# Last stage: routing weights of tiles 1 to 7 spread by transfers only, in eight pieces, and routing moved five units earlier

## The chip, the cores and the metric

One core of one Trainium2 chip runs the whole program in one launch. The metric is the device time of that launch in microseconds (us). A run without the profiler gives one time; the profiled execution gives a time of its own and a span from its first to its last instruction. The core's engines are named as in the profile: PE (TensorE, matmul), DVE (VectorE), ACT (ScalarE), POOL (GpSimd) and SP (SyncE), which here only issues transfers.

## The reference, cut to what matters

The program computes two layers on 16 x 256 tokens of width 128; the change is in the last quarter, a mixture of experts with one shared expert:

```python
def _L1_ffn_ref(x, centroids, expert_biases, Ws_up, Ws_down, W_up, W_down):
    TOP_K = 8
    B, S, D, F, E = (2, 128, 128, 64, 64)
    shared = jax.nn.silu(xf @ Ws_up) @ Ws_down
    aff = xf @ centroids.T
    _, idx = jax.lax.top_k(aff + expert_biases, TOP_K)
    w = jax.nn.sigmoid(jnp.take_along_axis(aff, idx, axis=1))
    w = w / (jnp.sum(w, axis=-1, keepdims=True) + 1e-08)
    cw = jnp.zeros((T, E)).at[jnp.arange(T)[:, None], idx].add(w)
    h = jax.nn.silu(jnp.einsum('td,edf->etf', xf, W_up))
    y = jnp.einsum('etf,efd->etd', h, W_down)
    return shared + jnp.einsum('etd,te->td', y, cw)
...
x = x + _L1_ffn_ref(_layernorm(x), ...)
```

The kernel computes all 64 experts for all tokens and multiplies by `cw`, which is zero for the experts that were not chosen.

## The kernel before, in words

The last stage handles the 4096 tokens in 8 tiles of 512 (`TT`). A tile has 33 units (`NU`): unit 0 is the shared expert, units 1 to 32 are pairs of experts, 2 x 64 hidden rows on the 128 partitions. For each unit PE makes `up` (three matmuls of 512 columns, `e_up`: high by high, high by low and low by high parts of weights and tokens, L2478 to L2480). ACT takes the silu (`e_silu`, L1227). DVE multiplies by the routing weight of the unit's two experts, spread over their 64 rows each (`e_h`, L2004). ACT rounds the product to a high part (`e_hi`, L1238), and the rest becomes the low part, on DVE for even units (`e_lo`, L2011) and on POOL for odd ones (L927). PE then adds `down` (three matmuls, `e_down`, L2496 to L2498) to the tile's sum. On PE, `down` of a unit stands four units behind `up` (`LAG = 4`). The order of every engine is written out by hand in the functions `pe_tile`, `act_tile`, `dve_tile`, `pool_tile`; tiles 2 to 5 are a loop of two rounds, the others are written out.

The routing weights of tile t + 1 are made during tile t. The steps of `routing` stand in DVE's program between the units, at the places that the table `STEP_AT` gives: `norm` (the layer norm, L1769), then PE turns the result (`x4_turned`, L2259, after unit `X4_TURN`), ACT copies it (`x4_T`), DVE splits it (`high`, `low`), PE makes the logits (`x4_logits`, L2267, after unit `X4_LOGITS`), and DVE takes the top 8, the sigmoid and the sum, down to `scaled` and `low_weights`. PE turns the weights (`x4_weights`, L2273, after unit `X4_SPREAD`), and ACT copies them from PSUM to `cwT` and `cwS`.

There are two ways from a row of weights to 64 partitions:

- Units 1 to 8 (`NS = 8`): a fourth matmul in `e_up` with a 0/1 matrix `selr` (L2483) writes the spread weights to a PSUM bank, `spread_bank`; silu goes to `sg4` in SBUF.
- Units 9 to 32: SP stores `cwS` to DRAM eight times (`cwd`, L624, eight DMAs of 96 KB), waits until all have landed, and loads it back, each row to eight partitions (`cwB`, L616), in `NPC = 4` pieces of six units, 1536 KB each, into `NBUF = 3` buffers. Silu stays in its PSUM bank, five of which take turns.

SP's program in order, for each tile: the store of the tile before's output (L649, behind a wait for `u_y`), the fourth piece (behind the `e_h` that frees its buffer), then for the next tile the eight stores of weights (behind `d_cw`, ACT's copy) and its first three pieces. PE's unit 0 also waits for `d_cw` of its own tile.

```python
            LAG = 4

            def pe_tile(t, p, before, N, S):
                for u in range(NU):
                    e_up(t, p, u)
                    if u >= LAG:
                        e_down(t, p, u - LAG)
...
                    if u == X4_TURN and N:
                        x4_turned(t + 1, t if before is not None else None)
                    if u == X4_LOGITS and N:
                        x4_logits(t + 1)
                    if u == X4_SPREAD and N:
                        x4_weights(t + 1)
```

Of the kernel before, what the change touches and what calls it, by code (L numbers as in the profile page):

```python
# [54 lines left out]
def bass_two_layers(nc, x, W1, b1, W2, b2, W3, b3, Wr, Wg, Wu, Wd, WkT, WqT, WvT, WuT, kln_w, kln_b, qln_w, qln_b,  # L55
# [32 lines left out]
    with ExitStack() as ctx:  # L88
# [209 lines left out]
        cwT = sb("cwT", [P, 2, TT], F32R)  # L298
# [31 lines left out]
            "blk_xT", "blk_xh", "blk_xl", "blk_gu", "blk_silu", "blk_h", "blk_hT", "blk_hh", "blk_hl", "blk_y", "blk_yb"))  # L330
# [13 lines left out]
        u_up, u_cw, u_sg, u_h, u_hh, u_hl, u_dn, u_oT, u_y, u_T = (sem(n) for n in (  # L344
            "e_up", "e_weight", "e_silu", "e_h", "e_hh", "e_hl", "e_down", "e_outT", "e_y", "e_out_T"))
# [22 lines left out]
        DVE_S, DVE_D, DVE_D1 = 4, 19, 20  # L368
# [59 lines left out]
        def broadcast_unit(u):  # L428

            return u > NS  # L430

        def rows_of_unit(u):

            piece, j = divmod(u - NS - 1, G)
            return piece, piece % NBUF, j

        def rows_loaded(piece, t):

            twice = piece % NBUF + NBUF < NPC
            return 16 * (2 * t + 1 + piece // NBUF if twice else t + 1)  # L440

        def up_bank(u):

            return u % 3 if u <= NS else (u - NS - 1) % 5

        def spread_bank(u):
# [3 lines left out]
        BANKS_USED = [(use, u, bank_(u)) for u in range(NP2 + 1) for use, bank_, there in (  # L450
            ("up", up_bank, True), ("spread", spread_bank, 0 < u <= NS)) if there]

        def wait_bank(eng, t, use, u):

            n = BANKS_USED.index((use, u, up_bank(u) if use == "up" else spread_bank(u)))
            earlier = [(a, v, t) for a, v, k in BANKS_USED[:n] if k == BANKS_USED[n][2]]
# [16 lines left out]
        X4_TURN, X4_LOGITS, X4_SILU, X4_SPREAD = 11, 14, 17, 30  # L473
# [50 lines left out]
        def _(sp_):  # L524
# [89 lines left out]
            def load_rows(t, piece):  # L614

                sp_.dma_start(cwB[:, piece % NBUF, :, :].rearrange("p u t -> p (u t)"),  # L616
                              cwd[t % 2, piece].rearrange("h r x -> (h r) x").unsqueeze(1).broadcast_to(
                                  [2 * CWR, F2 // CWR, G * TT])).then_inc(rows_in[piece % NBUF], 16)

            def spread_rows(t):  # L620

                sp_.wait_ge(d_cw, t + 1)
                for r in range(CWR):
                    sp_.dma_start(cwd[t % 2, :, :, r, :].rearrange("k h x -> (k h) x"), cwS[0:EB, :]).then_inc(rows_out, 16)  # L624
                sp_.wait_ge(rows_out, 16 * CWR * (t + 1))
                for piece in range(NBUF):
                    if t == 0 and piece == 0:
                        sp_.wait_ge(c_PV, 4 * B)
                        sp_.wait_ge(d_const, 2)
                    if t == 0 and piece == 1:  # L630
                        sp_.wait_ge(c_F1, 2 * B)
                    if t == 0 and piece == 2:
                        sp_.wait_ge(c_F5, B)
                    if t > 0:
                        last = max(k for k in range(NPC) if k % NBUF == piece)
                        sp_.wait_ge(u_h, (t - 1) * NP2 + NS + (last + 1) * G)
# [24 lines left out]
        def _(pool):  # L661
# [261 lines left out]
            def pool_tile(t, p, before, N, S):  # L923
                for u in range(1, NU, 2):
# [11 lines left out]
        def _(act):  # L936
# [280 lines left out]
            def e_silu(t, u):  # L1217
# [3 lines left out]
                up = bank[up_bank(u)]  # L1221
# [4 lines left out]
                else:  # L1226
                    act.activation(up if broadcast_unit(u) else sg4[:, u % 3, :], up, ACT.Silu).then_inc(u_sg, 1)  # L1227
# [16 lines left out]
            def act_tile(t, p, before, N, S):  # L1244
                for u in range(NU):
# [11 lines left out]
                    if u == X4_TURN and N:  # L1257
# [1328 lines left out]
```

## Time and profile before

| what | us |
|---|---|
| median of 3 runs | 1032.84 (1029.09, 1032.84, 1033.05) |
| the profiled execution's own time | 1029.95 |
| its span | 1028.1 |
| of it before the last stage's first matmul | 609.96 |
| tiles 0 to 6 of the last stage, start to start | 50.88, 51.31, 52.10, 51.66, 52.18, 51.60, 51.09 |
| tile 7, to the end of the span | 57.32 |
| PE busy in the whole span | 951.3 (93%) |
| DVE, ACT, POOL busy | 823.4 (80%), 701.3 (68%), 478.7 (47%) |

How to read it: a tile starts where PE begins `up` of unit 0 (the one matmul of `shh` with `xh`). Two kinds of length occur. The duration of one matmul of 512 columns is given as 0.39 us, but the next one starts 0.23 us after it, since they are pipelined; what an instruction costs its engine is the distance from its start to the next one's, called its pitch below. DMA share is the mean busy share of the 16 DMA engines in a stretch. A row of the timeline gives start, duration, engine, line, operation, what it writes and reads; in brackets the idle time of the engine ahead of it and what ended it. Rows with PEld, the loading of weights into PE, run beside PE and are left out. SPq stands for a transfer's issue on SP.

### The profile page before, as it was taken

The page shows a single profiled execution, that of the slowest core. Times are in us where ns is not written, and L with a number is a line of the kernel's source. Part 1 is how long each engine was busy: PE and PEld are TensorE (multiplying, and loading weights), DVE is VectorE, ACT ScalarE, POOL GpSimd, SP SyncE. Part 2 cuts the span into 40 slices and gives each one's busy share as a digit, 9 for nine tenths or more (in the row PEclk, how much of TensorE's full clock was granted, in tenths as well). Part 3 has the DMA queues.
Part 4 walks back from the last instruction along what each step waited for, and adds up shares of the span by engine and source line. Part 5 has one row for each costly group of instructions (what it writes and reads, how often), then busy time and mean ns, then how long its engine had stood idle before and what let it go on. Part 6 is the DMA issues. An engine that isn't in the chain of part 4 may idle for free.

```text
span 1028.1 us, 20126 instructions
## 1 busy us (share of the span) xinstructions
PE 951.3 (93%) x6082; PEld 757.1 (74%) x6115; DVE 823.4 (80%) x1938; ACT 701.3 (68%) x1394; POOL 478.7 (47%) x550
## 2 busy tenths in 40 slices
PE   3676998999789999999999979999999999999997
PEld 2554998999567677777767757777777777777786
DVE  6888776777878888888887668888888888797865
ACT  3663554555468777877787667777777778787875
POOL 3278781016456565656544304444444344443443
PEclk9666999999879999999999999999999999999999
DMA  8994332222201100110010019292929293939392
GB/s 258 402 389 155 109 93 61 69 68 66 65 24 29 33 25 22 32 32 22 24 30 12 1 31 207 72 221 67 226 63 219 68 207 77 204 82 206 82 206 63
DMA packets 69155, 110.99 MB, mean 108 GB/s; under 512 B 16783, under 2 KB 54706, under 8 KB 64962
## 3 DMA queue, kind: packets, MB, share of 16 engines
q1 hardware_dynamic: 64080, 100.72, 37.6%
q0 software_dynamic: 4384, 8.99, 2.8%
q8 instruction: 49, 0.80, 0.3%
q14 instruction: 48, 0.39, 0.1%
q10 hardware_dynamic: 594, 0.09, 0.0%
HBM read 70.90 MB, written 38.86 MB: 107 GB/s over the span
## 4 chain that ended last, share of the span: by engine, by line
PE 73%; DVE 14%; ACT 4%; DMA 4%; issue 3%; SPq 1%; POOLq 0%; DVEq 0%; ACTq 0%
PE ps L2496 5%; PE ps L2478 5%; PE ps L2480 5%; PE ps L2479 5%; PE ps L2498 5%; PE ps L2497 5%; DMA cwB<-cwd 3%; PE ps L2199 3%; PE ps L2309 3%; PE ps L2331 3%; DVE nm L1919 3%; PE ps L2303 3%; PE ps L2348 3%; PE ps L2177 2%; PE ps L2178 2%
## 5 line engine op out<-in xcount | busy, mean ns | idle before, releaser
L927 POOL TENSOR_TENSOR hl<-h,hh 128x512 fp32r<-128x512 f32 x128 | 167.5, 1308 | 255.8 <-ACT hh L1238 255.8
L1238 ACT ACTIVATE hh<-h 128x512 fp32r<-128x512 f32 (+1 forms) x264 | 165.4, 626 | 34.5 <-DVE h L2004 31.5
L2004 DVE TENSOR_TENSOR h<-ps,cwB 128x512 f32<-128x512 f32 x192 | 129.9, 682 | 44.3 <-ACT ps L1227 33.3
L1919 DVE TENSOR_REDUCE nm<-ps 128x4 f32<-128x512 f32 (+1 forms) x128 | 116.4, 952 | 38.1 <-PE ps L2331 35.9
L1227 ACT ACTIVATE ps<-ps 128x512 f32<-128x512 f32 x192 | 111.7, 582 | 36.1 <-PE ps L2480 34.7
L2478 PE MATMUL ps<-xh,wh 128*128 128x512 f32 x256 | 103.8, 406 | 0.0
L2496 PE MATMUL ps<-hh,wh 128*128 128x512 f32 x256 | 103.1, 403 | 0.6 <-POOL hl L927 0.6
L2011 DVE TENSOR_TENSOR hl<-h,hh 128x512 fp32r<-128x512 f32 (+1 forms) x136 | 96.2, 707 | 8.8 <-ACT hh L1238 7.6
L2479 PE MATMUL ps<-xl,wh 128*128 128x512 f32 x256 | 100.2, 391 | 0.0
L2498 PE MATMUL ps<-hh,wl 128*128 128x512 f32 x256 | 100.2, 391 | 0.0
L2480 PE MATMUL ps<-xh,wl 128*128 128x512 f32 x256 | 100.2, 391 | 0.0
L2497 PE MATMUL ps<-hl,wh 128*128 128x512 f32 x256 | 100.0, 391 | 0.0
L782 POOL DMA_INDIRECT yg<-ys,gps x64 | 62.9, 983 | 73.3 <-DMA ys<-yb 46.9
L704 POOL DMA_INDIRECT xs<-xo,posi x64 | 67.9, 1060 | 50.1 <-issue 49.8
L1123 ACT ACTIVATE pt<-ps 128x1024 f32<-128x1024 f32 x64 | 65.4, 1021 | 15.9 <-PE ps L2309 15.8
L1610 DVE TENSOR_TENSOR hb<-sg,ps 128x352 f32<-128x352 f32 x72 | 37.5, 521 | 35.1 <-ACT sg L1036 34.7
L1036 ACT ACTIVATE sg<-ps 128x352 f32<-128x352 f32 x72 | 33.3, 463 | 46.8 <-PE ps L2179 46.8
L2496 PEld LDWEIGHTS ps<-hh,wh 128*128 128x128 f32 x256 | 48.0, 188 | 20.0 <-POOL hl L927 7.0
L2199 PE MATMUL ps<-wd,hh 128*128 (+1 forms) x216 | 60.1, 347 | 1.9 <-DVE yb L1630 1.9
L2004 DVE TENSOR_TENSOR h<-sg,ps 128x512 f32<-128x512 f32 x64 | 43.6, 681 | 17.5 <-ACT sg L1227 17.2
L2478 PEld LDWEIGHTS ps<-xh,wh 128*128 128x128 f32 x256 | 48.3, 189 | 11.6 <-ACT sg L1227 2.6
L1227 ACT ACTIVATE sg<-ps 128x512 f32<-128x512 f32 x64 | 38.1, 595 | 27.0 <-PE ps L2480 27.0
(367 smaller groups left out, 2685.2 us busy)
## 6 DMA issues: line engine op xcount, KB each, us to landing
cwB<-cwd SPq DMA_DIRECT2D x32, 1536.0 KB, 15.1
ys<-zfill SPq DMA_DIRECT2D x13, 1536.0 KB, 22.8
cwd<-cwS SPq DMA_DIRECT2D x64, 96.0 KB
xb<-xs SPq DMA_DIRECT2D x72, 64.0 KB, 1.8
ys<-yb SPq DMA_DIRECT2D x72, 64.0 KB, 1.6
x_res<-in_L_attn_x_dram SPq DMA_DIRECT2D x4, 512.0 KB, 6.4
wst<-in_L_ffn_W_up_dram SPq DMA_DIRECT2D x32, 64.0 KB, 2.1
wst<-in_L_ffn_W_down_dram SPq DMA_DIRECT2D x32, 64.0 KB, 1.9
```

The lines of the kernel that those rows point to most:

```text
L927: pool.tensor_tensor(hl4[:, slot(u), :], h4[:, slot(u), :], hh4[:, slot(u), :].bitcast(F32), op=ALU.subtract).then_inc(u_hlp, 1)
L1227: act.activation(up if broadcast_unit(u) else sg4[:, u % 3, :], up, ACT.Silu).then_inc(u_sg, 1)
L1238: act.activation(hh4[r, slot(u), :], h4[r, slot(u), :], ACT.Copy).then_inc(u_hh, 1)
L1919: ins = dve.tensor_reduce(nm[:, u, 4 * g:4 * g + 4], o, axis=AX.X, op=ALU.max, negate=True)
L2004: dve.tensor_tensor(h4[:, slot(u), :], first, second, op=ALU.mult).then_inc(u_h, 1)
L2011: dve.tensor_tensor(hl4[r, slot(u), :], h4[r, slot(u), :], hh4[r, slot(u), :].bitcast(F32), op=ALU.subtract).then_inc(u_hl, 1)
L2478: pe.matmul(o, hi, xh4[:, p, :], start=True, stop=False)
L2479: pe.matmul(o, hi, xl4[:, p, :], start=False, stop=False)
L2480: pe.matmul(o, lo, xh4[:, p, :], start=False, stop=True).then_inc(u_up, 1)
L2496: pe.matmul(o, hi, hh4[r, slot(u), :], start=u == 0, stop=False)
L2497: pe.matmul(o, hi, hl4[r, slot(u), :], start=False, stop=False)
L2498: ins = pe.matmul(o, lo, hh4[r, slot(u), :], start=False, stop=u == NU - 1)
```

## The change

For tiles 1 to 7 the matmul that spreads weights goes away, and units 1 to 32 all take theirs from DRAM, in eight pieces of four units (1024 KB each) and four buffers. Tile 0 still spreads units 1 to 8 by matmul, and loads six pieces. The store to DRAM is four DMAs of 256 KB in place of eight of 96 KB: each DMA reads a row of `cwS` eight times. The routing steps come sooner: `x4_turned` after unit 6 (was 11), `x4_logits` after 13 (14), `x4_weights` after 25 (30); DVE's steps stand at units 1 to 22 (were 6 to 27); the statistics of tile t + 2 move from unit 3 to 24, and POOL's part of them from 5 to 25. The steps that made the high and low parts of the first 16 weights go away in tiles 1 to 7, as does ACT's copy to `cwT`. PE's turned output goes to the bank of its own sum, no longer to bank 6, so `x4_turned` need not wait for the output. SP's program gets, per tile, one late piece ahead of the output's store, three behind it, then the four stores of the next tile's weights and four pieces.

```diff
-        NB = NP2 - NS
-        EP, EB = 2 * NS, 2 * NB
-        HB = 64
+        EP = 2 * NS
+        HB = E2
...
-        NPC, NBUF = 4, 3
-        G = NB // NPC
+        NPC, NBUF = 8, 4
+        G = NP2 // NPC
+        P0 = NS // G
...
-        def broadcast_unit(u):
-
-            return u > NS
+        def spread_unit(t, u):
+
+            return isinstance(t, int) and t == 0 and 0 < u <= NS
+
+        def buffer_of(piece):
+
+            return (piece + P0) % NBUF
...
-        X4_TURN, X4_LOGITS, X4_SILU, X4_SPREAD = 11, 14, 17, 30
+        X4_TURN, X4_COPY, X4_LOGITS, X4_SILU, X4_SPREAD = 6, 7, 13, 15, 25
+
+        STATS_AT = 24
...
-                for r in range(CWR):
-                    sp_.dma_start(cwd[t % 2, :, :, r, :].rearrange("k h x -> (k h) x"), cwS[0:EB, :]).then_inc(rows_out, 16)
-                sp_.wait_ge(rows_out, 16 * CWR * (t + 1))
+                for j in range(G):
+                    sp_.dma_start(cwd[t % 2, :, :, :, j * TT:(j + 1) * TT].rearrange("k h r t -> (k h) r t"),
+                                  cwS[j:HB:G, :].unsqueeze(1).broadcast_to([HB // G, CWR, TT])).then_inc(rows_out, 16)
+                sp_.wait_ge(rows_out, 16 * G * (t + 1))
...
+            def early_pieces(t):
+
+                store_weights(t)
                 for piece in range(NBUF):
...
+                    sp_.wait_ge(u_h, (t - 1) * NP2 + (piece + NBUF + 1) * G)
                     load_rows(t, piece)
 
-            def rows_again(t):
-
-                for piece in range(NBUF, NPC):
-                    sp_.wait_ge(u_h, t * NP2 + NS + (piece - NBUF + 1) * G)
-                    load_rows(t, piece)
-
-            spread_rows(0)
+            def late_piece(t, piece):
+
+                sp_.wait_ge(u_h, t * NP2 + (piece - NBUF + 1) * G)
+                load_rows(t, piece)
+
+            first_pieces()
             for t in range(T // TT):
                 if t > 0:
+                    late_piece(t, NBUF)
                     sp_.wait_ge(u_y, t)
                     sp_.dma_start(out_tok[:, (t - 1) * SUB:t * SUB, :], y4[:, (t - 1) % 2, :, :]).then_inc(o_out[(t - 1) % 2], 16)
-                rows_again(t)
+                for piece in range(NBUF + (1 if t > 0 else P0), NPC):
+                    late_piece(t, piece)
                 if t + 1 < T // TT:
-                    spread_rows(t + 1)
+                    early_pieces(t + 1)
...
-                act.activation(cwT[:, p, :], x4_bank(n)[:, :], ACT.Copy)
+                else:
+                    act.activation(cwT[:, :], x4_bank(n)[:, :], ACT.Copy)
                 act.activation(cwS[:, :], x4_bank(n)[0:HB, :], ACT.Copy).then_inc(d_cw, 1)
...
-            STEP_AT = (6, 12, 13, 15, 15, 16, 17, 18, 19, 20, 21, 22, 23, 24, 24, 25, 26, 27)
+            STEP_AT = (1, 8, 10, 14, 14, 15, 16, 17, 18, 18, 19, 20, 20, 21, 21, 22)
...
-                if u > 0 and not broadcast_unit(u):
+                if spread_unit(t, u):
                     wait_bank(pe, t, "spread", u)
-                    pe.matmul(bank[spread_bank(u)][:, :], selr[:, 2 * u - 2:2 * u, :].rearrange("p e f -> p (e f)"), cwT[:, p, :],
-                              start=True, stop=True).then_inc(u_cw, 1)
+                    pe.matmul(bank[spread_bank(u)][:, :], selr[:, 2 * u - 2:2 * u, :].rearrange("p e f -> p (e f)"), cwT[:, :],
+                              start=True, stop=True).then_inc(gu_r, 1)
```

Three places show how the instructions move. A row has the line, the operation, what it writes and reads, its size and the semaphores it waits for. First PE, at the start of tile 6, `up` of units 1 and 2 with the `down` of the tile before between them; before:

```order
L2478 MATMUL ps<-xh,wh 128x512 [waits e_h]
L2479 MATMUL ps<-xl,wh 128x512
L2480 MATMUL ps<-xh,wl 128x512
L2483 MATMUL ps<-cwT,selr 128x512 [waits e_h]
L2496 MATMUL ps<-hh,wh 128x512 [waits e_hl]
L2497 MATMUL ps<-hl,wh 128x512
L2498 MATMUL ps<-hh,wl 128x512
```

and now:

```order
L2490 MATMUL ps<-xh,wh 128x512 [waits e_h]
L2491 MATMUL ps<-xl,wh 128x512
L2492 MATMUL ps<-xh,wl 128x512
L2508 MATMUL ps<-hh,wh 128x512 [waits e_hl]
L2509 MATMUL ps<-hl,wh 128x512
L2510 MATMUL ps<-hh,wl 128x512
```

The fourth matmul of `up` is gone, here and in units 1 to 8 of each of tiles 1 to 7.

Second SP, one tile in the middle: the eight stores of weights (L624) and what follows until the next stores; before:

```order
L624 DMA cwd<-cwS 8x6x512 [waits r2_done]
L624 DMA cwd<-cwS 8x6x512 x7
L616 DMA cwB<-cwd 128x1x3072 [waits e_h,weight_rows_out]
L616 DMA cwB<-cwd 128x1x3072 [waits e_h] x2
L649 DMA out_dram<-y 128x4x128 [waits e_y]
L616 DMA cwB<-cwd 128x1x3072 [waits e_h]
```

and now:

```order
L633 DMA cwd<-cwS 128x1x512 [waits r2_done]
L633 DMA cwd<-cwS 128x1x512 x3
L625 DMA cwB<-cwd 128x1x2048 [waits e_h,weight_rows_out]
L625 DMA cwB<-cwd 128x1x2048 [waits e_h] x4
L666 DMA out_dram<-y 128x4x128 [waits e_y]
L625 DMA cwB<-cwd 128x1x2048 [waits e_h] x3
```

Five pieces stand ahead of the output's store, where three stood, and three behind it, where one stood; r2_done is `d_cw`, e_h is `u_h`, e_y is `u_y`.

Third DVE, tile 6, the end of the routing steps; before, from unit 24 on:

```order
L1881 TENSOR_SCALAR s<-s 128x4 [waits dve_d]
L1882 RECIPROCAL s<-s 128x4 [waits dve_d]
L2004 TENSOR_TENSOR h<-ps,cwB 128x512 [waits e_hl_pool,e_silu]
L2011 TENSOR_TENSOR hl<-h,hh 128x512 [waits e_hh]
L1814 TENSOR_TENSOR g<-g,s 128x4x16 [waits dve_d]
L1817 TENSOR_TENSOR cs<-g,s 128x4x4x6 x2
L2004 TENSOR_TENSOR h<-ps,cwB 128x512 [waits e_hl,e_silu]
L1887 TENSOR_SCALAR cwh<-g 128x4x16 [waits dve_d]
L2004 TENSOR_TENSOR h<-ps,cwB 128x512 [waits e_hl_pool,weight_rows_in0,e_silu]
L2011 TENSOR_TENSOR hl<-h,hh 128x512 [waits e_hh]
L1822 COPY cs<-cwh 128x4x16 [waits dve_d]
L1823 TENSOR_TENSOR cs<-g,cwh 128x4x16
```

and now, from unit 20 on:

```order
L1824 TENSOR_TENSOR g<-g 128x256 [waits dve_d,r2_exp]
L1892 TENSOR_REDUCE s<-g 128x4 [waits dve_d]
L2015 TENSOR_TENSOR h<-ps,cwB 128x512 [waits e_hl_pool,weight_rows_in3,e_silu]
L2022 TENSOR_TENSOR hl<-h,hh 128x512 [waits e_hh]
L1893 TENSOR_SCALAR s<-s 128x4 [waits dve_d]
L1894 RECIPROCAL s<-s 128x4 [waits dve_d]
L2015 TENSOR_TENSOR h<-ps,cwB 128x512 [waits e_hl,e_silu]
L1835 TENSOR_TENSOR cs<-g,s 128x4x8x4 [waits dve_d]
L1835 TENSOR_TENSOR cs<-g,s 128x4x8x4
```

Two steps share a unit in more places than before, four small steps are gone, and the last one stands at unit 22 in place of 27.

## Rows read from the trace of the kernel before

**Rows 1.** Windows by tile: length, busy PE, PEld, DVE, ACT, POOL, clock, DMA share, GB/s.

```profile
660.84:712.15 51.31, 50.46 (x227) 39.95 (x226) 43.65 (x93) 39.01 (x72) 22.19 (x18) 1.00 0.63 144
919.69:970.78 51.09, 50.39 (x227) 40.04 (x226) 42.51 (x85) 39.10 (x72) 20.98 (x16) 1.00 0.64 145
```

**Rows 2.** Timeline, PE in unit 2 of tile 1: pitch and the spreading matmul.

```profile
664.50 0.39 PE L2483 MATMUL ps<-cwT,selr 128*128 128x512 f32 x1
664.73 0.39 PE L2496 MATMUL ps<-hh,wh 128*128 128x512 f32 x1
```

**Rows 3.** Waits in the last stage: who for whom, total us, times, longest.

```profile
PE ps L2267 <- DVE xl L1780: 6.8, 7, 1.4
```

**Rows 4.** Timeline of tile 7, unit 27, without routing: from up to down.

```profile
1010.73 0.39 PE L2480 MATMUL ps<-xh,wl 128*128 128x512 f32 x1
...
1011.76 0.69 DVE L2004 TENSOR_TENSOR h<-ps,cwB 128x512 f32<-128x512 f32 x1 [0.67 <-ACT ps L1227]
...
1013.00 0.62 ACT L1238 ACTIVATE hh<-h 128x512 fp32r<-128x512 f32 x1
...
1013.81 1.29 POOL L927 TENSOR_TENSOR hl<-h,hh 128x512 fp32r<-128x512 f32 x1 [1.43 <-ACT hh L1238]
...
1016.39 0.39 PE L2496 MATMUL ps<-hh,wh 128*128 128x512 f32 x1
```

**Rows 5.** Timeline of tile 1, unit 26, behind routing steps: up and DVE's product.

```profile
702.04 0.40 PE L2480 MATMUL ps<-xh,wl 128*128 128x512 f32 x1
...
705.48 0.68 DVE L2004 TENSOR_TENSOR h<-ps,cwB 128x512 f32<-128x512 f32 x1
```

**Rows 6.** Timeline of DVE in tile 2: products of units 15 and 28, steps between.

```profile
740.05 0.69 DVE L2004 TENSOR_TENSOR h<-ps,cwB 128x512 f32<-128x512 f32 x1 [2.22 <-ACT ps L1227]
...
758.18 0.68 DVE L1887 TENSOR_SCALAR cwh<-g 128x64 fp32r<-128x64 f32 x1
...
760.23 1.28 DVE L2004 TENSOR_TENSOR h<-ps,cwB 128x512 f32<-128x512 f32 x2
```

**Rows 7.** Timeline of SP from tile 2's weights to tile 3's.

```profile
711.49 5.40 SPq L624 DMA_DIRECT2D cwd<-cwS  x8
719.03 1.85 SPq L616 DMA_DIRECT2D cwB<-cwd  x3
...
737.86 0.53 SPq L616 DMA_DIRECT2D cwB<-cwd  x1
763.59 5.42 SPq L624 DMA_DIRECT2D cwd<-cwS  x8
```

**Rows 8.** Timeline, end of tile 2: weights turned, copied twice, tile 3's start.

```profile
761.05 0.60 PE L2273 MATMUL ps<-ident,cs 128*128 128x128 f32 x4
...
762.99 0.58 ACT L1111 ACTIVATE cwS<-ps 64x512 f32<-64x512 f32 x1
...
764.25 0.40 PE L2478 MATMUL ps<-xh,shh 128*64 128x512 f32 x1
```

**Rows 9.** The tile view of cwB: its 32 loads, issue to landing.

```profile
DMA to landing us min/median/max: 9.6/15.1/23.7
```

**Rows 10.** Windows in tile 1, as rows 1: stores, a piece, the fourth, nothing.

```profile
661.60:667.40 5.80, 5.80 (x27) 4.80 (x26) 4.23 (x7) 4.87 (x10) 2.58 (x2) 1.00 0.43 132
...
676.50:684.00 7.50, 7.50 (x36) 6.04 (x35) 5.67 (x11) 6.18 (x11) 3.69 (x3) 1.00 1.03 222
...
691.00:699.90 8.90, 8.90 (x41) 7.38 (x40) 8.90 (x25) 6.96 (x13) 3.56 (x4) 1.00 0.87 200
699.90:711.40 11.50, 11.50 (x52) 8.71 (x51) 10.76 (x23) 9.27 (x18) 5.43 (x5) 1.00 0.00 1
```

**Rows 11.** Timeline of DVE in tile 2: first product, and norm at unit 6.

```profile
715.47 0.68 DVE L2004 TENSOR_TENSOR h<-sg,ps 128x512 f32<-128x512 f32 x1
...
724.23 2.01 DVE L1769 TENSOR_SCALAR xm<-x_res,mv,rstd 128x128 f32 x4
```

**Rows 12.** The line view of norm in the last stage: ns min/median/max of one.

```profile
L1769 DVE TENSOR_SCALAR xm<-x_res,mv,rstd x28: 332/335/1432, 621.0 to 933.4; 128x128 f32 x16, 128x128 f32<-128x128 f32 x12
```

More of the change, by code:

```diff
@@ L426, in tiles_of, with up_bank, banks_used @@
             tile(last, 1, (last - 1, 0, last // 2), False, False)
[L428 to L430 removed]
+        def spread_unit(t, u):
+            return isinstance(t, int) and t == 0 and 0 < u <= NS
+        def buffer_of(piece):
+            return (piece + P0) % NBUF
         def rows_of_unit(u):
[L434 to L435 removed]
+            piece, j = divmod(u - 1, G)
+            return piece, buffer_of(piece), j
         def rows_loaded(piece, t):
[L439 to L444, printed above, removed]
+            return 16 * (2 * t + piece // NBUF + (1 if buffer_of(piece) < NBUF - P0 else 0))
+        def up_bank(t, u):
+            if isinstance(t, int) and t == 0:
+                return u % 3 if u <= NS else (u - NS - 1) % 5
+            return u % 5
         def spread_bank(u):
             return 3 + u % 2
[L450 to L451 removed]
+        def banks_used(t):
+            return [(use, u, up_bank(t, u) if use == "up" else spread_bank(u)) for u in range(NU) for use in ("up", "spread")
+                    if use == "up" or spread_unit(t, u)]
         def wait_bank(eng, t, use, u):
[L455 to L456 removed]
+            here = banks_used(t)
+            n = next(n for n, (a, v, _) in enumerate(here) if (a, v) == (use, u))
+            earlier = [(a, v, t) for a, v, k in here[:n] if k == here[n][2]]
             if not earlier:
@@ L459, in wait_bank @@
                     return
-                earlier = [(a, v, t - 1) for a, v, k in BANKS_USED if k == BANKS_USED[n][2]]
+                earlier = [(a, v, t - 1) for a, v, k in banks_used(t - 1) if k == here[n][2]]
             a, v, t_of = earlier[-1]
@@ L622, in spread_rows, with store_weights @@
+            def store_weights(t):
                 sp_.wait_ge(d_cw, t + 1)
-                for r in range(CWR):
-                    sp_.dma_start(cwd[t % 2, :, :, r, :].rearrange("k h x -> (k h) x"), cwS[0:EB, :]).then_inc(rows_out, 16)
-                sp_.wait_ge(rows_out, 16 * CWR * (t + 1))
-                for piece in range(NBUF):
[L627 to L636, printed above, removed]
-                    load_rows(t, piece)
@@ L1226, in e_silu @@
                 else:
-                    act.activation(up if broadcast_unit(u) else sg4[:, u % 3, :], up, ACT.Silu).then_inc(u_sg, 1)
+                    act.activation(sg4[:, u % 3, :] if spread_unit(t, u) else up, up, ACT.Silu).then_inc(u_sg, 1)
             def e_hi(t, u):
@@ L2043, in dve_tile @@
                         last_attended(u)
-                    if u == 3 and S:
+                    if u == STATS_AT and S:
                         x4_stats(t + 2, p)
@@ L2252, in _, with x4_turned @@
             pe.wait_ge(c_const, 1)
-            def x4_turned(n, free):
+            def x4_turned(n):
                 pe.wait_ge(d_xn, n + 1)
-                if free is not None:
-                    pe.wait_ge(u_y, free)
+                if not (isinstance(n, int) and n == 0):
+                    pe.wait_ge(d_cw, n)
                 for k in range(SUB):
@@ L2422, in pe_turn @@
                 if i == B - 1:
-                    x4_turned(0, None)
+                    x4_turned(0)
                 values(1)
@@ L2520, in pe_tile @@
                     if u == 7 and before is not None:
-                        out_T(before[0])
+                        out_T(before[0], 1 - p)
                     if u == X4_TURN and N:
-                        x4_turned(t + 1, t if before is not None else None)
+                        x4_turned(t + 1)
                     if u == X4_LOGITS and N:
```

93 lines of the change are left out of this document (47 added, 46 removed).

## The prediction

> **What bounds the kernel now.** I read the windows by tile first [rows 1]: in a tile of 51.3 us PE is busy 50.5 us at a granted clock of 1.00, the level of 2.4 GHz, DVE 43.7, ACT 39.0, and the 16 DMA engines have a share of 0.63. PE sets the pace, so the next thing to read is what PE does and waits for. A 512-column matmul costs PE its pitch, 0.23 us [rows 2], not the 0.39 us of its duration. 33 units of six such matmuls are 198 x 0.2275 = 45.1 us; four groups of small ones (turns of the output, the normed tokens and the weights, some 0.4 each by pitch, 0.60 by duration [rows 8]; the logits, 0.9) 2 us, and eight spreading matmuls 1.8 us. That makes 48.9 us; the other 2 to 3 us of a tile are waits and the short hitches behind a change of shape (some 0.8 us).
>
> The view of waits names the largest: the logits wait for DVE's `low` part, 6.8 us in 7 tiles [rows 3]. The rest comes from DVE. Where no routing step interferes, the product `h` of a unit starts 1.03 us after the start of its last `up` matmul; its low part is finished at 1015.10 and PE wants it at 1016.39, 1.3 us later [rows 4]. ACT's rounding would have waited for the silu ahead of it anyway, about 0.5 us (it starts 1.24 us after `h`, which takes 0.69). So `h` may be late by some 1.8 to 2 us before PE stands. Behind the routing steps of tile 1 the product of unit 26 starts 3.44 us after its `up` [rows 5], 2.4 us late: over that mark. What tile 1 has left for it is 51.3 - 48.9 - 0.8 (hitches) - 1.0 (logits) = 0.6 us.
>
> **The change, part by part.**
>
> *Spreading matmuls.* 7 tiles x 8 = 56 go away. They are on PE, which has no slack: 56 x 0.23 = **-12.9 us**. In their place units 1 to 8 multiply by `cwB`; the product takes 0.68 us from either place [rows 6, 11], so DVE pays nothing.
>
> *Logits.* `low` moves from DVE's unit 13 to 10, the logits from PE's unit 14 to 13. The three units between are 3 x 1.36 = 4.1 us, where DVE's own lateness is 1 to 2 us at most. The wait [rows 3] should go: **-6.8 us**. Nothing else is late next there: `norm` stands at unit 1, its turn on PE at unit 6, five units (6.8 us) behind it.
>
> *DVE's steps, squeezed.* From the product of unit 15 to that of unit 28 DVE never idles, 740.05 to about 760.9 [rows 6]: 20.8 us for 13 units against PE's 13 x 1.36 = 17.7. `h` and half a low part are 0.9 us per unit, 11.7 in all, so the steps are 9 us with their semaphore gaps. Four small steps go, about 1 us (the largest has 0.68 [rows 6]), 8 us stay. Now they stand in units 14 to 22: 9 x 0.9 + 8 = 16.1 us against 9 x 1.36 = 12.3, and DVE ends up to 3.5 us late where it was 2.4 to 2.8. The statistics, 1.4 us, follow at unit 24 before that is worked off. PE loses what exceeds 2 us: 1.4 in place of 0.6. 7 tiles x 0.8 = **+5.6 us**.
>
> *The first piece.* This is the new wait. Unit 1's product now needs piece 0, and DVE stands in order, so `norm` and all that follows stands behind it. The chain starts at PE's turn of the weights after unit 25. Before: turn at 761.05, two copies, stores issued at 763.59 [rows 7, 8], 2.5 us. Now one copy (0.5 us less), but DVE is later there: 2.3. Eight stores took 5.40 us to issue and 2.1 more to be complete [rows 7]; four take 2.7 + 2.1 = 4.8, a little more perhaps since each is 256 KB. A piece of 1536 KB took 9.6 us from issue to landing when nothing was ahead [rows 9], of which 1573 kB at 222 GB/s [rows 10] are 7.1; 1024 KB take 4.7 + 2.5 = 7.2. Sum: 14.3 us after the turn. PE gets from there to the next tile in 0.46 + 7 x 1.36 = 10.0 us, and DVE wants unit 1's product 3.3 us into the tile (715.47 against 712.15) [rows 11, 1]. So the piece comes 14.3 - 13.3 = 1.0 us late. Behind it stands `norm`: 2.0 us in the loop's tiles 2 to 5 [rows 11], about 1.1 in the others (four of 0.34, overlapped; only the loop has the long one) [rows 12]. In the loop tiles the product of unit 2 then starts about 7.5 us into the tile, 3.3 late; its low part is ready at 9.8, PE wants it at 8.9, and unit 3's costs 0.35 more: 1.25 us x 4. In tiles 0, 1 and 6 it is 0.2 to 0.5; tile 7 has no routing and stays under the mark. **+5.9 us**.
>
> The store's and the piece's price are the unknowns. From below: if the store takes no longer than one DMA's issue and landing (0.7 + 2.1 us) the piece is early and the term is 0. From above: if its 1049 kB go at the 132 GB/s at which the 96 KB stores went [rows 10], 7.9 + 1.4 + 0.8 = 10.1 us in place of 4.8, every tile stands 5 us longer, +35 us. Those 132 GB/s were set by issue (0.68 us per 96 KB), with the engines 0.43 busy, so I take 4.8.
>
> *The following pieces* come every 4.7 us, four units take 5.5 us: they gain 0.8 each and stay ahead of DVE. *The DMA ring* as a whole: 8 x 1.049 MB and the output's 0.26 (512 x 128 x 4 bytes) at 200 to 224 GB/s [rows 10] are 39 to 43 us, with store and first latency 45 to 49.5, against a tile of some 50 us; the 11.5 us of rest that the ring has now [rows 10] shrinks to a few. More DMAs and fewer bytes in each speak against this: the Trainium skill, "DMA: Bandwidth & Descriptors", section "Bandwidth", advises 1 MiB or more per DMA, as a smaller one loses to its fixed part. The pieces here are just 1 MiB, and queued pieces show no gap: a share of 1.03 across the border of two [rows 10].
>
> *POOL, ACT, SP.* POOL's two steps move with the statistics, it is half idle (22 of 51 us) [rows 1]. ACT loses one copy, 7 x 0.5, beside other work: 0. SP has one more piece ahead of the output's store, whose buffer is free by then (unit 4 against unit 9): 0. Tile 0 keeps its matmuls.
>
> *Sum:* -12.9 - 6.8 + 5.6 + 5.9 = -8.2, on the profiled execution's 1029.95: **1022 us**. The median of the runs shown, 1032.84, lies 2.9 above that execution, and one run (1029.09) below it; I make no correction. About 0.5% (5 us) is what a measurement of this kernel can tell from no change.
>
> **The rivals.**
>
> *The new waits eat the gain.* The first piece lands 3 us late or more, or DVE's squeeze costs 2 us. Each us of lateness beyond what I took is about 1 us per tile, 7 us: one more for both gives 1029, no change that can be told. For it: the chain to the piece has four links, each with a latency that I scaled. Against it: late products at the tile's start are partly absorbed.
>
> *The DMA ring becomes the bound (slower).* A tile then lasts 8.65 MB over the rate + 6.3 us. This overtakes today's 51.6 us once loading falls under 8.65 / 45.3 = 191 GB/s. At 180 GB/s a tile is 54.4 us: 7 x 2.8 = 20 us more, 1050. For it: the lowest loading row has 200 GB/s, only 5% above the point, and the rows of `cwd` lie 8 KB apart now in place of 12. Against it: three pieces in a row held 222. The Trainium skill, the same page, section "Latency and other measured facts", tells that HBM rows at large powers of two apart copy slower, its cases from 512 KiB on. No run here shows what 8 KB do; the 12 KB rows are no power of two.
>
> *Both new costs stay hidden.* If the store is done in 3 us and DVE's lateness is taken up by the four units between `up` and `down`, only the first two terms count and half of the squeeze: about 1013. Against it: DVE's lateness costs PE already today [rows 5].
>
> *The change doesn't bring the routing forward*, as one step waits for something else (DVE's `high` for ACT's copy, say): the weights come at unit 30 as before, the piece 6.8 us later, and each tile grows by 5 us or so. All the steps ahead have slack of several us; I fold it into the slower case.
>
> **How the numbers follow.** Forecast 0.50 (1022, own range 1016 to 1027); gain eaten 0.23 (1029); both hidden 0.13 (1013); slower 0.14 (1045 and more, most of it the ring). The first and third cases lie under 1027.7 (0.5% below the median), but for the forecast's upper edge: faster 0.61, same 0.25, slower 0.14. The range leaves out the far half of the ring's case and the best of the hidden one: 1011 to 1036.
>
> **What would show it.** In the profile after: no spreading matmul outside tile 0; no wait of the logits for `xl`; DVE's first product of tiles 1 to 7 waiting for `cwB` about 1 us; PE waiting for low parts of units 2 and 3 in the loop's tiles, and again around units 20 to 25; tiles of about 50 us; a DMA share of 0.8 to 0.9. It is wrong if loads run under 190 GB/s, if the first product waits 3 us, or if the logits still wait.

## The result, and the profile after

The changed kernel takes **1046.35 us** (median of 7 runs, 1045.49 to 1048.57) against 1030.85 for the kernel before, measured with it (8 runs, 1029.09 to 1033.25): a ratio of 1.0152, 95% interval 1.0136 to 1.0168. It is 1.5% slower; the prediction had 1022 us and 0.8% faster. The profiled execution has a span of 1045.1 us (before 1028.1).

First the windows by tile of the kernel after, tiles 1, 4, 6 and 7. The columns are those of [rows 1]: length, busy PE, PEld, DVE, ACT and POOL, granted clock, DMA share, GB/s.

```profile
662.07:715.38 53.31, 50.89 (x220) 39.55 (x219) 44.80 (x89) 38.30 (x72) 23.09 (x18) 0.97 0.82 183
818.82:885.02 66.20, 54.23 (x220) 41.30 (x218) 45.45 (x89) 38.63 (x71) 22.76 (x18) 0.87 0.66 148
936.61:987.80 51.19, 49.00 (x220) 38.47 (x218) 43.63 (x81) 38.30 (x71) 21.02 (x16) 1.00 0.85 190
987.80:1045.10 57.30, 49.73 (x219) 39.71 (x217) 35.57 (x54) 39.09 (x71) 21.98 (x17) 0.98 0.70 156
```

Set beside the table of before, all tiles are:

| part | before | after | difference |
|---|---|---|---|
| ahead of the stage | 609.96 | 606.96 | -3.0 |
| tile 0 | 50.88 | 55.11 | +4.2 |
| tile 1 | 51.31 | 53.31 | +2.0 |
| tiles 2, 3 | 52.10, 51.66 | 51.77, 51.67 | -0.3 |
| tile 4 | 52.18 | 66.20 | **+14.0** |
| tiles 5, 6, 7 | 51.60, 51.09, 57.32 | 51.59, 51.19, 57.30 | +0.1 |
| span | 1028.1 | 1045.1 | +17.0 |

The first row can't be laid to the change: in the experiments below the stage starts at 606.5 to 609.4 us, in no order. Two things are to be explained: one tile that loses 14 us, and six that gain nothing although eight matmuls went out of each and, in all but the last, the wait for the logits.

**Tile 4.** It is the first tile of the loop's second round. Five rows of the view of waits in the last stage follow. Two of them, DVE's waits for `issue`, fall in tile 4 alone (`issue`: the engine waits for nothing that the profile shows):

```profile
PE ps L2508 <- DVE hl L2022: 24.7, 26, 5.7
DVE h L2015 <- DMA cwB<-cwd: 19.3, 6, 4.0
DVE hl L2022 <- issue: 9.0, 1, 9.0
DVE h L2015 <- issue: 7.3, 1, 7.3
PE ps L2495 <- DVE h L2015: 1.8, 1, 1.8
```

The end of the chain of waits, cut to 818 to 832 us, tells where DVE stood. DVEq is its sequencer, and L422 is the line of the loop:

```profile
819.13 0.06 DVEq L422
819.19 9.40 issue
828.59 0.09 DVEq L422
828.68 0.05 issue
828.73 0.69 DVE hl L2022
829.42 7.01 issue
```

After the last product of tile 3 DVE's sequencer takes the jump back and has nothing to run for 9.4 us; it runs one instruction and has nothing again for 7.0. The other engines jump back here too, and do not stand. These rows of the loop's line, from 816 to 830 us, have the first instruction behind the jump:

```profile
L422 ACTq FUSED_REGOPS  x1: 59/59/59, 818.8 to 818.8; - x1
...
L422 POOLq FUSED_REGOPS  x1: 59/59/59, 820.0 to 820.0; - x1
L422 DVEq FUSED_REGOPS  x1: 85/85/85, 828.6 to 828.6; - x1
```

ACT had jumped at 818.5, POOL at 819.7 and PE at 817.3, and each went on 0.3 us later; DVE had jumped at 819.1. No run shows why DVE alone had to wait. What it waits for is seen in the DMA queues, here from 819.7 to 826.2 us and from 826.2 to 828.8:

```profile
q1 hardware_dynamic: 195, 1.47, 103.8%
...
q1 hardware_dynamic: 82, 0.55, 97.5%
q14 instruction: 1, 0.01, 1.2%
```

For 6.5 us the DMA engines move pieces alone. Then one packet of instructions gets through (at 826.33 us, with 8 KB), and DVE resumes 2 us later. The second comes at 834.25, DVE goes on at 836.72. SP issues the first four pieces just there, from 817.58 to 820.3, as the timeline of SP shows (the weights of tile 2 above, those of tile 4 below):

```profile
707.24 3.15 SPq L633 DMA_DIRECT2D cwd<-cwS  x4
713.96 13.51 SPq L625 DMA_DIRECT2D cwB<-cwd  x5
...
810.59 3.14 SPq L633 DMA_DIRECT2D cwd<-cwS  x4
817.58 25.61 SPq L625 DMA_DIRECT2D cwB<-cwd  x5
```

In the kernel before the same jump, at 816.95, fell among the stores, and the pieces were issued from 823.73 on. DVE's timeline there:

```profile
817.03 0.68 DVE L2004 TENSOR_TENSOR h<-ps,cwB 128x512 f32<-128x512 f32 x1
820.29 0.69 DVE L2011 TENSOR_TENSOR hl<-h,hh 128x512 fp32r<-128x512 f32 x1 [2.58 <-ACT hh L1238]
...
922.20 0.89 DVE L2011 TENSOR_TENSOR hl<-h,hh 128x512 fp32r<-128x512 f32 x1 [0.70 <-ACT hh L1238]
```

It stood 2.58 us, where the other tiles have 0.70 to 0.78 (the last row is tile 6), and PE felt 0.5 of it. The trace lays the wait to ACT, which had long been done. In the timeline of PE after, the wait is followed by matmuls at twice the pitch:

```profile
823.37 0.39 PE L2492 MATMUL ps<-xh,wl 128*128 128x512 f32 x1
829.47 0.80 PE L2508 MATMUL ps<-hh,wh 128*128 128x512 f32 x1 [5.71 <-DVE hl L2022]
830.06 0.63 PE L2509 MATMUL ps<-hl,wh 128*128 128x512 f32 x1
830.49 0.63 PE L2510 MATMUL ps<-hh,wl 128*128 128x512 f32 x1
```

0.43 us from start to start is the lower level of the clock, 1.2 GHz: the granted clock is 0.50 from 829.4 to 832.2 us, behind the 5.7 us for which PE stood. The tile's mean grant is 0.87, and PE loses to it some 4 us on top of 10 us of waiting (two stops of 6.1 and 6.3 us, in place of the 1 us that tile 2 has at each of these points).

**The other tiles.** The start of tile 2, DVE:

```profile
720.98 0.69 DVE L2015 TENSOR_TENSOR h<-ps,cwB 128x512 f32<-128x512 f32 x1 [2.78 <-DMA cwB<-cwd]
...
722.18 2.07 DVE L1788 TENSOR_SCALAR xm<-x_res,mv,rstd 128x128 f32 x4
724.18 1.27 DVE L2015 TENSOR_TENSOR h<-ps,cwB 128x512 f32<-128x512 f32 x2
```

The first product starts 5.6 us into the tile, where 3.3 was wanted: 2.3 us late, and some 3.5 in tiles 1 and 7. PE then exceeds its pitch at 5.9 and at 9.8 us into the tile, by 0.8 and 0.9 in tile 2 (1.9 and none in tile 7, which has no norm).

**Tile 0** loses otherwise. Its timeline, DVE and PE:

```profile
612.11 2.06 DVE L1788 TENSOR_SCALAR xm<-x_res,mv,rstd 128x128 f32<-128x128 f32 x4
614.09 1.27 DVE L2015 TENSOR_TENSOR h<-sg,ps 128x512 f32<-128x512 f32 x2
...
612.61 0.39 PE L2492 MATMUL ps<-xh,wl 128*128 128x512 f32 x1
614.82 0.50 PE L2495 MATMUL ps<-cwT,selr 128*128 128x512 f32 x1 [1.82 <-DVE h L2015]
```

A spreading matmul needs the bank that unit 2's product reads, and this product now stands behind norm, at unit 1.

### The profile page after: what moved, and what is told of

Its sections match the earlier page's. It is cut to its first block, busy times and chain, and to the rows that moved or that the text cites. A ratio compares the mean times of both kernels' runs of the same rounds, so it can differ in the third digit from the quotient of the medians.

```text
span 1045.1 us, 19952 instructions
## 1 busy us (share of the span) xinstructions
PE 945.3 (90%) x6026; PEld 746.2 (71%) x6059; DVE 828.2 (79%) x1909; ACT 696.2 (67%) x1387; POOL 483.2 (46%) x550
## 4 chain that ended last, share of the span: by engine, by line
PE 56%; DVE 20%; DMA 8%; issue 7%; ACT 5%; SPq 2%; POOL 1%; DVEq 0%; POOLq 0%; ACTq 0%
DMA cwB<-cwd 4%; PE ps L2210 3%; PE ps L2320 3%; PE ps L2508 3%; DMA cwd<-cwS 3%; PE ps L2314 3%; PE ps L2342 3%; PE ps L2490 3%; PE ps L2359 3%; PE ps L2491 2%; PE ps L2510 2%; PE ps L2492 2%; PE ps L2509 2%; DVE hl L2022 2%; DVE nm L1930 2%
## 5 line engine op out<-in xcount | busy, mean ns | idle before, releaser
L945 POOL TENSOR_TENSOR hl<-h,hh 128x512 fp32r<-128x512 f32 x128 | 169.6, 1326 | 271.1 <-ACT hh L1257 271.0
L2015 DVE TENSOR_TENSOR h<-ps,cwB 128x512 f32<-128x512 f32 x248 | 168.3, 683 | 56.1 <-ACT ps L1246 26.8
L1246 ACT ACTIVATE ps<-ps 128x512 f32<-128x512 f32 x248 | 144.2, 581 | 34.3 <-PE ps L2492 33.3
L2508 PE MATMUL ps<-hh,wh 128*128 128x512 f32 x256 | 107.1, 418 | 13.5 <-DVE hl L2022 12.7
L2022 DVE TENSOR_TENSOR hl<-h,hh 128x512 fp32r<-128x512 f32 (+1 forms) x136 | 102.8, 756 | 18.4 <-issue 9.0
L2492 PEld LDWEIGHTS ps<-xh,wl 128*128 128x128 f32 x256 | 49.0, 192 | 10.9
L2510 PEld LDWEIGHTS ps<-hh,wl 128*128 128x128 f32 x256 | 48.8, 191 | 10.7
```

The source lines that it names most:

```text
L945: pool.tensor_tensor(hl4[:, slot(u), :], h4[:, slot(u), :], hh4[:, slot(u), :].bitcast(F32), op=ALU.subtract).then_inc(u_hlp, 1)
L1246: act.activation(sg4[:, u % 3, :] if spread_unit(t, u) else up, up, ACT.Silu).then_inc(u_sg, 1)
L2015: dve.tensor_tensor(h4[:, slot(u), :], first, second, op=ALU.mult).then_inc(u_h, 1)
L2022: dve.tensor_tensor(hl4[r, slot(u), :], h4[r, slot(u), :], hh4[r, slot(u), :].bitcast(F32), op=ALU.subtract).then_inc(u_hl, 1)
L2492: pe.matmul(o, lo, xh4[:, p, :], start=False, stop=True).then_inc(u_up, 1)
L2508: pe.matmul(o, hi, hh4[r, slot(u), :], start=u == 0, stop=False)
```

## The experiments

Theory A: DVE's jump back in the loop costs the 14 us, since its fetch of instructions queues behind the pieces; the late first piece and norm cost the rest. Theory B, the prediction's own slower rival: the transfers are the bound. Each ratio is to the kernel before in the same call, with its 95% interval.

**1. The changed kernel, loop written out.**

```diff
-            with eng.Fori(1, (last - 1) // 2) as it:
+            for it in range(1, (last - 1) // 2):
```

> The changed kernel with its loop (tiles 2 to 5 in two rounds) written out as four tiles. Theory A: the 14 us that tile 4 lost are DVE's waits for its own instructions after the jump back from tile 3 to tile 4 (9.0 and 7.3 us in the profile after), since the fetch of those instructions queues behind the 1024 KB pieces that SP issues just there. Without a jump tile 4 takes 51.2 us like tile 6 (from 66.2), and tiles 2, 3 and 5 lose the long norm (2.06 us for about 1.1), 0.4 to 0.6 each: 1046.35 - 15.0 - 1.5 = 1030. Theory B: the pieces themselves are late or slow in tile 4, the transfers being the bound: tile 4 stays above 60 us, the run above 1040. Theory C: instructions in straight order are fetched too late as well, with more code now: the waits for issue move to other tiles, 1040 or more.

Measured: 1032.72 us, ratio 1.0033 (1.0019 to 1.0046), against 1.0152 with the loop. The tile of the jump, in the windows:

```profile
817.88:869.94 52.06, 49.55 (x220) 38.20 (x218) 45.23 (x89) 38.40 (x71) 23.11 (x18) 1.00 0.84 188
```

52.06 in place of 66.20, at a full clock, with the same transfers at the same places: A holds, B and C fall. What A had wrong is the 1.5 us from norm: it takes 2.08 us in the written-out tiles too.

**2. The kernel before, loop written out:** the same edit.

> The kernel before with the same loop written out, the control for the run above. Theory A: there the jump fell between the stores and the pieces and cost DVE about 1 us at tile 4; with it the long norm goes, so tiles 2 to 5 (52.1, 51.7, 52.2, 51.6 us) become as tiles 1 and 6 (51.3, 51.1): 2 to 3 us less, 1028. Theory B and C: within 1 us of the kernel before, or more.

Measured: 1025.58, ratio 0.9959 (0.9947 to 0.9972). DVE's wait at the start of tile 4 is 0.70 us now, so the 2.58 us were the jump's. The loop's tiles all take 51.1 us. What made them longer is not norm, which has 2.20 us here and 2.01 in the loop; PE's hitch at the logits is 1.1 us in place of 1.3 to 1.8, and why stays open. By the ratios the loop costs the changed kernel 12 us and the kernel before 4, so some 8 us of the change's loss hang on it; without a loop on either side the changed kernel is still 7 us slower.

**3. Loop kept, three of tile 4's pieces held back.**

```diff
-                    sp_.wait_ge(u_h, (t - 1) * NP2 + (piece + NBUF + 1) * G)
+                    sp_.wait_ge(u_h, t * NP2 + 1 if t == 4 and piece else (t - 1) * NP2 + (piece + NBUF + 1) * G)
```

> The changed kernel with its loop, but SP holds the second, third and fourth piece of tile 4 until the first product of tile 4 is made, so that at the jump only one piece stands ahead of DVE's fetch. Theory A: the first wait for instructions shrinks from 9.0 us to about 4.5 (one piece in the rings), the second from 7.3 to about 2; tile 4 takes 55 to 58 us in place of 66.2: 1035 to 1038. Theory B: pieces issued later can only come later; tile 4 takes as long as before or some us longer, 1046 to 1051.

Measured: 1038.47, ratio 1.0078 (1.0063 to 1.0094). DVE at the jump:

```profile
825.44 0.69 DVE L2022 TENSOR_TENSOR hl<-h,hh 128x512 fp32r<-128x512 f32 x1 [6.02 <-issue]
827.92 0.69 DVE L2015 TENSOR_TENSOR h<-ps,cwB 128x512 f32<-128x512 f32 x1 [1.78 <-issue]
```

The waits fall from 9.0 and 7.3 us to 6.0 (one piece ahead) and 1.8 (none), and tile 4 to 56.8. Transfers that were issued later made the kernel faster, which B can't do.

**4. Written out, the weights turned one unit sooner.**

```diff
-        X4_TURN, X4_COPY, X4_LOGITS, X4_SILU, X4_SPREAD = 6, 7, 13, 15, 25
+        X4_TURN, X4_COPY, X4_LOGITS, X4_SILU, X4_SPREAD = 6, 7, 13, 15, 24
```

> As the written-out changed kernel, with PE's turn of the routing weights one unit sooner (after unit 24, was 25; DVE's last step stays at unit 22). The first piece then starts 1.36 us sooner. Theory A has the rest of the loss in the late first piece: in the profile after it comes 2.3 to 3.9 us late, and PE stands 0.8 us over its pitch at 5.9 us into a tile and 0.8 at 9.8. With 1.36 less lateness these 1.6 us per tile fall to 0.3 to 0.8: 6 to 9 us less than the written-out kernel, 1021 to 1024. Rival: norm, which stands behind the first product, makes those waits whenever the piece comes: within 2 us of the written-out kernel. Rival: DVE is not done with the weights at unit 24, PE stands there 1 us per tile, and nothing is gained.

Measured: 1024.43, ratio 0.9938 (0.9922 to 0.9954); 8 us less than the first. In its waits, where the first had 22.8 us for `cwB`:

```profile
DVE h L2015 <- DMA cwB<-cwd: 10.5, 6, 2.2
PE ps L2284 <- DVE cs L1835: 6.3, 7, 0.9
```

Both hold: the first piece was the price, and PE now waits 0.9 us per tile for the weights, and still gains. The two waits at a tile's start shrink to 0.1 and 0.2 to 0.9 us.

**5. Written out, norm at unit 4.**

```diff
-        X4_TURN, X4_COPY, X4_LOGITS, X4_SILU, X4_SPREAD = 6, 7, 13, 15, 25
+        X4_TURN, X4_COPY, X4_LOGITS, X4_SILU, X4_SPREAD = 8, 9, 14, 16, 25
...
-            STEP_AT = (1, 8, 10, 14, 14, 15, 16, 17, 18, 18, 19, 20, 20, 21, 21, 22)
+            STEP_AT = (4, 10, 11, 15, 15, 16, 17, 17, 18, 18, 19, 20, 20, 21, 21, 22)
```

> The written-out changed kernel with norm at DVE's unit 4 in place of 1, and what follows it one or two units later up to the logits (turn after unit 8, logits after 14); the weights are turned after unit 25 as there. The first piece comes as late as before. Theory (norm behind the first product is part of the price): PE's two waits at 5.9 and 9.9 us into a tile (1.0 and 0.8 over the pitch) become one of 0.6 to 0.9, 0.9 to 1.2 per tile less in tiles 1 to 6, and in tile 0, where norm at unit 1 held a spreading matmul for 2.3 us and the clock fell after it, 4 us less: 9 to 11 less than the written-out kernel's 1032.7, 1022 to 1024. Rival (the late piece alone is the price): tiles 1 to 6 as in the written-out kernel, only tile 0 gains: 1028 to 1029.

Measured: 1026.91, ratio 0.9986 (0.9972 to 0.9999), by the ratios 4.8 us less than the first, between the two. Tile 0 gains 2.8 (51.8 us). In the others the second wait goes, as expected, but the first stays at 0.8 to 1.8 us, and the steps, squeezed harder, cost 0.4 more at 33 us into the tile. In the profiled execution, which took 1031.21 us, three tiles also run at the lower clock for some units behind the first wait. Outside tile 0 the late piece is the larger part of the price, norm the smaller.

**6. As 4, with norm later in tile 0 alone.**

```diff
+            return (9, 10, 14, 16, 24) if isinstance(t, int) and t == 0 else (6, 7, 13, 15, 24)
...
+            STEP_AT_0 = (5, 11, 11, 15, 15, 16, 17, 17, 18, 18, 19, 20, 20, 21, 21, 22)
```

> As the kernel with the turn after unit 24, with tile 0's norm at unit 5 (was 1) and its turn after unit 9, tiles 1 to 7 unchanged. Theory: in tile 0 the bank into which unit 2's weights are spread waits for a product that stands behind norm; without it the wait of 2.2 us and the stretch at half clock behind it go, and tile 0 takes 51 us in place of 55.4: 1024.4 - 4.3 = 1020. Rival: the first units of tile 0 are slow for what stands ahead of the stage, norm or not: within 1 us of 1024.4.

Measured: 1022.34, ratio 0.9928 (0.9911 to 0.9946). The wait of 2.2 us is gone, and tile 0 takes 53.6 us in place of 55.4 in the profiles. The ratios of 4 and 6 overlap, so the total doesn't tell; half of the expected gain isn't there. In this profile tile 0 begins at the lower clock for 5.8 us, in that of 4 for 2.8; in the profile of 7, where tile 0 is the same, it takes 52.3 us.

**7. As 6, the steps from two units sooner on.**

```diff
-            STEP_AT = (1, 8, 10, 14, 14, 15, 16, 17, 18, 18, 19, 20, 20, 21, 21, 22)
+            STEP_AT = (1, 8, 9, 12, 12, 13, 14, 15, 16, 17, 18, 19, 20, 20, 21, 22)
```

The logits stand after unit 12 here.

> As the kernel above, and the routing steps of DVE begin two units sooner (the logits after unit 12, from near_zero on at unit 12, was 14), with the last one still at unit 22. If DVE's squeeze costs what I took (1.4 us per tile, and now 0.9 more where PE waits for the weights at unit 24), two more units of 0.46 us of DVE's slack each give back 0.9 per tile: 6 less, 1014. Rival: the logits wait for the low part again, 1 us per tile: 1018 to 1020.

Measured: 1015.29, ratio 0.9859 (0.9840 to 0.9879): faster than both kernels. A plain tile, in its windows:

```profile
660.78:710.20 49.42, 48.58 (x220) 38.59 (x219) 44.45 (x89) 38.39 (x71) 22.68 (x18) 1.00 0.88 199
```

It was 50.4 in the run before it: the squeeze was worth about 1 us per tile, as taken, and no wait of the logits came back.

**8. Written out, four copies of each row in DRAM in place of eight.**

```diff
-        CWR = 8
+        CWR = 4
```

> The written-out changed kernel with four copies of each weight row in DRAM in place of eight: a store has 128 KB in place of 256, and each row is loaded to 16 partitions. Theory: the store takes 6.7 us from its first issue to the first piece's issue (4.8 predicted), since its four transfers follow each other at 1.25 us; at half the bytes it takes 0.78 x 4 + 2.1 = 5.2, the first piece comes 1.5 us sooner, and as with the turn one unit sooner 6 to 9 us go: 1024 to 1027. Rival: the store's time is issue and latency, not bytes: within 2 us of 1032.7. Rival: 16 partitions that read one row slow the loads: 1040 and more.

Measured: 1129.57 to 1179.26 us in six runs; the fastest of them is 9.8% slower than the kernel before. The store's price, which it was to test, shows in one place only, the store ahead of tile 0, with no load in flight. From its first issue to that of the first piece it took 4.2 us (606.37 to 610.62), and 6.8 in the first experiment (607.23 to 614.02). Half the bytes took 2.5 us off, of which the issue of the four is 0.7 (2.54 us in place of 3.23): the larger part of that link goes by bytes. In the other tiles something else came in. Here are this kernel's windows in a stretch of loads (of the execution that took 1179.26 us), and those of the first experiment below:

```profile
741.00:757.00 16.00, 11.98 (x39) 8.94 (x39) 6.52 (x12) 7.29 (x14) 3.83 (x3) 0.74 0.51 118
```

```profile
721.00:737.00 16.00, 14.71 (x68) 11.53 (x68) 14.95 (x25) 13.11 (x25) 7.46 (x6) 1.00 1.02 221
```

The loads run at half the rate with half of the DMA engines busy, and PE, starved, at a lower clock. A load's outermost dimension is now 8 rows and was 16. The Trainium skill, "DMA: Bandwidth & Descriptors", section "Why a DMA increments its semaphore by 16 and not by 1", says that a transfer uses the largest number of engines, up to 16, that divides the outermost dimension on both of its sides: eight here. The share of 0.51 agrees.

**9. The kernel of 7 with the loop put back:** the edit of 1, reversed.

> The fastest kernel so far (written out, turn after unit 24, tile 0's norm later, steps two units sooner; 1015.3 us) with the loop put back. Theory A: the pieces still fall on the jump from tile 3 to tile 4, so DVE again waits for its instructions, and the loop's tiles have the long norm: 13.6 us more, as between the written-out changed kernel and the changed one, 1029, no better than the kernel before. Rival: with the pieces 1.36 us sooner the jump comes when more of the queue is gone, and the waits halve: 1021 to 1024.

Measured: 1029.01, ratio 1.0004 (0.9992 to 1.0016). DVE at the jump:

```profile
817.48 0.69 DVE L2026 TENSOR_TENSOR hl<-h,hh 128x512 fp32r<-128x512 f32 x1 [7.86 <-issue]
825.59 0.69 DVE L2019 TENSOR_TENSOR h<-ps,cwB 128x512 f32<-128x512 f32 x1 [7.42 <-issue]
```

A again, on another base: 13.7 us more than 7, and only tile 4 grows, to 63.4. The jump alone takes back all that the rest has gained.

**10. The changed kernel, loop kept, each piece in four transfers.**

```diff
-                sp_.dma_start(cwB[:, buffer_of(piece), :, :].rearrange("p u t -> p (u t)"),
...
+                for j in range(G):
+                    sp_.dma_start(cwB[:, buffer_of(piece), j, :],
+                                  cwd[t % 2, piece, :, :, j * TT:(j + 1) * TT].rearrange("h r x -> (h r) x").unsqueeze(1).broadcast_to(
+                                      [2 * CWR, F2 // CWR, TT])).then_inc(rows_in[buffer_of(piece)], 16)
```

> The changed kernel with its loop, each piece of 1024 KB loaded by four transfers of 256 KB, so that a packet has 2 KB (one unit's row) in place of 8 KB; order, bytes and waits for a whole piece are as they were. In the profile before, where the jump fell among 2 KB packets of the stores, it cost DVE about 1 us. Theory A, with the fetch waiting behind what is already lined up ahead of it (8 KB packets of 0.58 us each): with packets or transfers a quarter as long the waits of 9.0 and 7.3 us fall to 2 to 4 us each, tile 4 takes 52 to 55 us: 1032 to 1036. Rival: the fetch waits until the bytes asked for before it are through, whatever their size: tile 4 stays at 66 us, 1046. Rival: smaller transfers load slower, all tiles grow: over 1046.

Measured: 1038.10, ratio 1.0083 (1.0053 to 1.0113).

```profile
825.70 0.69 DVE L2023 TENSOR_TENSOR hl<-h,hh 128x512 fp32r<-128x512 f32 x1 [3.69 <-issue]
831.45 0.69 DVE L2016 TENSOR_TENSOR h<-ps,cwB 128x512 f32<-128x512 f32 x1 [5.06 <-issue]
```

The waits halve, and tile 4 takes 58.5: better than the first rival, short of the 52 to 55 that A gave. But the run doesn't show that the smaller parts do it. SP takes about 0.6 us to issue a transfer of either size, and when DVE jumps SP has begun its third: 3 x 256 KB here, 3 x 1024 KB in the kernel after, and one of 1024 KB in experiment 3. The first waits are 3.7, 9.0 and 6.0 us. So what stands ahead counts, though not in proportion; its amount and the size of its parts were not told apart. The Trainium skill, the page "DMA: Bandwidth & Descriptors", section "Queues, rings and completion order", tells that a DMA engine changes from one queue to the next only after a whole packet of several descriptors. No run here shows where such a packet ends: in the kernel after the first fetch got through at 826.33 us, in the midst of the second piece, whose last record of 8 KB starts at 827.95.

**11. The kernel of 7, each piece in four transfers:** the edits of 7 and 10 together.

> The fastest kernel so far (written out, 1015.3 us), with each piece loaded by the same four transfers of 256 KB; there is no jump in it. It shows what the smaller transfers cost by themselves: if they load at the same rate, within 2 us of 1015.3; if the fixed part of each transfer counts, the first piece comes later and the time is 3 to 8 us more.

Measured: 1017.05, ratio 0.9887 (0.9865 to 0.9909), 1.8 us more than 7, with intervals that overlap. Transfers of 256 KB cost little or nothing here, so that 10's gain comes from the wait at the jump.

## Why the prediction was wrong

Right: *Spreading matmuls*: gone outside tile 0; tile 7, which has no routing, takes 55.5 us in the kernels of experiments 4 and 7 against 57.32, just 8 x 0.23 less. *Logits*: the wait of [rows 3] is gone. *DVE's squeeze*: PE loses about 1.4 us per tile from 34 to 40 us into it, as taken. *The ring*: the pieces run at 227 GB/s from 715.3 to 733.0 us, a little above [rows 10], so the slower rival was the wrong one:

```profile
708.50:713.60 5.10, 5.07 (x22) 3.61 (x21) 4.94 (x8) 4.78 (x10) 4.72 (x5) 1.00 0.93 202
715.30:733.00 17.70, 16.32 (x74) 12.28 (x72) 12.44 (x21) 12.49 (x24) 6.30 (x5) 1.00 1.03 227
```

Wrong, in order of size:

- **The step that was missing.** The sum has no term for the loop's jump: 14 us in tile 4, 12 by experiment 1. The change moves the pieces from 6.8 us behind DVE's jump to 1.5 us ahead of it, and I asked only whether the ring could carry them; the fetch of instructions is a transfer too. The trace before had the sign of it, which I did not look for: DVE's 2.58 us at the start of tile 4, 0.70 to 0.78 in the others. The Trainium skill, "Runtime: NRT & Kernel Launch", section "Instruction fetch mechanics", warns that a taken branch to a page that isn't at hand stalls its engine until a DMA has brought it. DVE's waits agree, and this case adds their size: 1.8 us where no piece stands ahead, 9.0 behind pieces of 1024 KB. PE, ACT and POOL took the same jump in 0.3 us.
- **The first piece, +5.9 in the sum, was 10.7 without tile 4.** PE's waits at the starts of the other six tiles are 1.5 to 2.0 us each. From the turn (704.77) to the stores took 2.5 us (2.3 in the prediction), the stores 6.7 (4.8), the piece 7.0 (7.2). The missed link is the store's: the upper row just above shows 202 GB/s at a share of 0.93, so its 1049 kB set the time and not the issue alone, near the middle between my two bounds; at half the bytes the link took 4.2 us (experiment 8). The piece came 2.3 to 3.5 us late, not 1.0. Experiment 4 confirms the link by what 1.36 us less give back.
- **Tile 0, +4.2 against 0.2 to 0.5.** I held that "Tile 0 keeps its matmuls" and so counted only norm; that unit 2's bank would be held behind it was not followed. I also took norm as 1.1 us outside the loop, reading [rows 12] as overlapped. It takes 2.2 us there and 2.0 in the loop before, and 2.1 in every tile after.

With the late piece and norm the plain tiles come out even: tile 6 gains 1.8 by matmuls and 0.8 at the logits, and pays 1.9 at its start and 0.8 for the squeeze. The rival "the new waits eat the gain" described these tiles; the slower result itself came from a mechanism that none of my cases had. The written-out kernel's 1032.7 lies under the range's upper end, 1036, but by mis-sized terms that happen to add up there, and not because the case was foreseen.

## What to carry to other kernels

When a change moves long transfers, look at what else uses the DMA engines at their new place, and above all whether some engine jumps back there: a loop's jump can bring a transfer that can't be seen in the program. Not every jump does: here DVE stood and PE, ACT and POOL did not. A chain of waits with `issue` behind the loop's line names the engine. Write the loop out, or keep large transfers off its edge. A chain store, landing, load, landing is worth measuring link by link, as each us of it is paid in every round; here a start 1.36 us sooner gave back 8 us.

## What the runs showed of the hardware

- DVE's waits at the jump were 9.0 + 7.3 us behind pieces of 1024 KB, 6.0 + 1.8 with one piece ahead, 3.7 + 5.1 behind transfers of 256 KB. PE, ACT and POOL took the same jump in 0.3 us. Behind a wait of 5.7 us PE ran at 0.43 us per matmul for a while (granted clock 0.50), so the two waits cost 4 us more.
- Loads with 8 rows in their outermost dimension kept half of the DMA engines busy: 118 GB/s in place of 221, 1129.57 us in the fastest run.
- Four stores of 256 KB, each row read eight times, took 6.8 us from the first issue until SP saw them all landed; four of 128 KB took 4.2.
- With loads in packets of 2 KB in place of 8 KB the kernel took 1.8 us more in 1015, with intervals that overlap.
